# The engines' loops outside the attention written out, with constants for waits and slices

**Profiler page.** The page is one execution under the profiler, slowest core; times in us unless marked ns, Lnnn a source line. Parts: engine busy times, 40 slices in busy tenths (PEclk is TensorE's granted clock), DMA queues, the critical chain, the costliest instruction groups (busy, mean ns, idle before and its releaser), DMA issues. The chain is left out here.

```text
span 2784.3 us, 38616 instructions
## 1 busy us (share of the span) xinstructions
PE 2365.4 (85%) x12378; PEld 1217.4 (44%) x12379; DVE 1947.6 (70%) x4510; ACT 1507.8 (54%) x1980; POOL 471.0 (17%) x468
## 2 busy tenths in 40 slices
PE   6968599999946647999999999999999999678886
PEld 2558566666634422333333333333333333255554
DVE  4647633333328857888888878888888885388895
ACT  1113211111112222888888878888888889454552
POOL 0013121111143210000000000000000000177775
PEclk8975579999979875999999989999999999788898
DMA  5136301111143343133323313323331330277775
GB/s 175 68 112 216 107 27 45 45 43 45 43 109 106 136 135 51 32 59 61 52 39 60 61 31 60 61 43 49 60 57 38 57 60 25 73 222 220 240 209 172
DMA packets 126093, 243.85 MB, mean 88 GB/s; under 512 B 28902, under 2 KB 69350, under 8 KB 119562
## 3 DMA queue, kind: packets, MB, share of 16 engines
q1 hardware_dynamic: 88682, 147.77, 23.2%
q0 software_dynamic: 27056, 85.09, 10.5%
q10 hardware_dynamic: 10224, 9.31, 1.0%
HBM read 187.67 MB, written 53.37 MB: 87 GB/s over the span
## 5 line engine op out<-in xcount | busy, mean ns | idle before, releaser
L1571 DVE TENSOR_REDUCE t_peak<-t_mx_ps 128x2 f32<-128x1024 f32 (+1 forms) x896 | 936.5, 1069 | 196.7 <-PE t_mx_ps L1668 186.0
L1631 ACT ACTIVATE t_p<-t_sT_ps 128x1024 f32<-128x1024 f32 x1024 | 992.0, 1022 | 132.5 <-PE t_sT_ps L1693 132.4
L1668 PE MATMUL t_mx_ps<-t_k,t_q 48*128 48x512 f32 x1792 | 506.1, 444 | 87.1 <-DVE t_peak L1571 87.1
L1704 PE MATMUL t_pv_ps<-t_p,t_v 128*32 128x512 f32 x4096 | 549.8, 609 | 0.7 <-ACT t_p L1631 0.6
L1693 PE MATMUL t_sT_ps<-t_q,t_k 50*128 50x512 f32 x2048 | 489.0, 443 | 14.4 <-DMA t_q<-t_negT 10.0
L1693 PEld LDWEIGHTS t_sT_ps<-t_q,t_k 50*128 50x128 f32 x2048 | 206.3, 186 | 354.5 <-ACT t_p L1631 280.6
L1668 PEld LDWEIGHTS t_mx_ps<-t_k,t_q 48*128 48x128 f32 x1792 | 221.9, 190 | 304.3 <-DVE t_peak L1571 233.2
L1868 POOL DMA_INDIRECT p_Y<-in_L_table_dram,p_sl x256 | 258.8, 1011 | 232.7 <-DVE p_sl L1953 156.3
L1540 POOL COPY t_v<-v 128x256 f32<-128x256 f32 x32 | 12.7, 400 | 1219.5 <-PE t_pv_ps L1704 1219.5
L1035 DVE TENSOR_TENSOR e_fuse<-e_u_ps,e_silu 128x512 f32<-128x512 f32 x71 | 49.1, 692 | 207.0 <-PE e_u_ps L969 207.0
L1639 ACT ACTIVATE t_gain<-t_sT_ps 128x1024 f32<-128x1024 f32 x128 | 131.0, 1023 | 102.0 <-PE t_sT_ps L1668 102.0
(11 more groups left out here) (220 smaller groups left out, 2674.0 us busy)
## 6 DMA issues: line engine op xcount, KB each, us to landing
t_q<-qk_dram SPq DMA_DIRECT2D x192, 128.0 KB, 4.9
t_k<-qk_dram SPq DMA_DIRECT2D x192, 128.0 KB, 7.7
qk_dram<-c_parts SPq DMA_DIRECT2D x32, 512.0 KB, 3.9
ys_dram<-e_y ACTq DMA_DIRECT2D x71, 128.0 KB, 1.7
od_dram<-t_o SPq DMA_DIRECT2D x128, 64.0 KB
od<-od_dram SPq DMA_DIRECT2D x16, 512.0 KB, 6.3
t_kd<-kd_dram SPq DMA_DIRECT2D x192, 32.0 KB, 7.7
x_res<-in_L_attn_x_dram SPq DMA_DIRECT2D x1, 4096.0 KB, 20.9
```

The lines of the kernel that those rows point to most:

```text
L1571: nc.vector.reduce_max(peak[:, w, at:at + count], mx_ps[:, 0:2, :] if count == 2 else mx_ps[:, 2:3, :], AX.X).then_inc(mx_read, 1)
L1631: nc.scalar.activation(probs[:, kt % 2, hf * 1024:(hf + 1) * 1024].rearrange("p (j n) -> p j n", n=512), sT_ps[:, slot], ACT.Exp).then_inc ...
L1668: return nc.tensor.matmul(to, q[half:half + ROWS, u, m * P:(m + 1) * P], keys[half:half + ROWS, u], start=True, stop=True)
L1704: mm = nc.tensor.matmul(pv_ps[j * VW:(j + 1) * VW, :], v[:, u, kt, :], probs[:, kt % 2, j * 512:(j + 1) * 512], start=(kt == 0), stop=(kt ...
```

**Starting point.**

| what | value |
|---|---|
| time, median of 3 runs | 2777.82 us (2777.65 to 2779.14) |
| the profiled execution's own time | 2786.16 us |
| its span | 2784.3 us |
| instructions counted in it | 38616 |
| TensorE busy | 2365.4 us (85%) |
| VectorE busy | 1947.6 us (70%) |
| ScalarE busy | 1507.8 us (54%) |
| GpSimd busy | 471.0 us (17%) |
| product-key stage, 2380 to 2785 us | TensorE 299.78, VectorE 315.20, ScalarE 184.78, GpSimd 258.83 us busy |

**Task.**

```python
def _L0_attn_ref(x, Wq, bq, Wk, bk, Wv, bv, gamma, beta):      # linear attention, 16 heads of 16
    q, k, v = relu(x @ Wq.T + bq), relu(x @ Wk.T + bk), x @ Wv.T + bv
    kv, k_sum = einsum('bnhd,bnhp->bhdp', k, v), k.sum(axis=1)
    out = einsum('bnhd,bhdp->bnhp', q, kv) / maximum(einsum('bnhd,bhd->bnh', q, k_sum), 1e-6)
    return layernorm(out + x) * gamma + beta
def _L0_ffn_ref(x, ...):                                       # 8 experts of width 512, the best 2 per token
    weights, indices = top_k(softmax(x @ router), 2)           # weights go through a softmax again
    return sum over the 2 of weight * ((silu(x @ gating[e]) * (x @ up[e])) @ down[e])
def _L1_attn_ref(x, Wqkv, Wo):                                 # softmax attention, 16 heads of 16, with rope
    return softmax(q @ k.T * 16 ** -0.5) @ v @ Wo
def _L1_ffn_ref(x, w_q, keys, w_down, w_up):                   # product keys: 8 heads, 2 x 64 keys, 16384 rows
    sim = einsum('pbnhd,hkpd->pbnhk', x @ w_q, keys)           # the best row of each head
    h = gelu(x . w_down[indices]) * relu(scores)
    return einsum('bnhk,bnhkd->bnd', h, w_up[indices])
x = L0_attn_x                                                  # (2, 2048, 256) f32
for each of the two layers:
    sa, ca, ga, sb, cb, gb = split(silu(c) @ wmod)             # ga and gb kept at least 0.25 from zero
    x = x + ga * attn(layernorm(x) * (1 + ca) + sa)
    x = x + gb * ffn(layernorm(x) * (1 + cb) + sb)
return x
```

**Change tried.** Seventeen hardware loops become Python loops, so that every turn is written out with a constant for its number. Waits, slice addresses and counts of steps become constants with it. `wait_alone` puts out a single wait where its value is a constant. The tensor work, the transfers and their order stay. The experts' weight addresses are still read from memory into a register, since they hang on the data.

```diff
--- before.py
+++ after.py
@@ -66,6 +66,9 @@
 def wait_alone(eng, sem, value):
 
 
+    if isinstance(value, int):
+        eng.wait_ge(sem, value)
+        return
     r = eng.to_reg(value)
     eng.wait_ge(sem, 1)
     eng.wait_ge(sem, r)
@@ -228,7 +231,7 @@
                 sp.dma_start(bkv[:, D:2 * D], io["L0_attn_bv"].partition_broadcast(P)).then_inc(w_in, 16)
                 sp.nop().then_inc(h_out, 16)
                 sp.nop().then_inc(q_out, 16)
-                with sp.Fori(0, NG) as g:
+                for g in range(0, NG):
                     sp.wait_ge(h_ready, g + 1)
                     sp.dma_start(k.h_dram[bass.ts(g, GT), :].rearrange("(s p) d -> p s d", p=P), h[:]).then_inc(h_out, 16)
                     wait_alone(sp, q_ready, DC * (g + 1))
@@ -295,7 +298,7 @@
                 shift(0)
                 dve.wait_ge(w_in, W_IN)
 
-                with dve.Fori(0, NG - 1) as g:
+                for g in range(0, NG - 1):
                     o.turn(g, LN_STEPS, LN_STEPS)
                     statistics(g + 1)
                     tile(g, 0)
@@ -331,7 +334,7 @@
                 deviation(0)
                 turned(0)
                 act.wait_ge(w_in, W_IN)
-                with act.Fori(0, NG - 1) as g:
+                for g in range(0, NG - 1):
                     deviation(g + 1)
                     queries(g)
                     turned(g + 1)
@@ -394,7 +397,7 @@
                 pe.wait_ge(w_in, W_IN)
                 queries(0)
                 group(0, True)
-                with pe.Fori(1, NG - 1) as g:
+                for g in range(1, NG - 1):
                     group(g, True)
                 group(NG - 1, False)
 
@@ -484,7 +487,7 @@
                 load(0)
                 weights(0)
                 load(1)
-                with sp.Fori(2, NG) as g:
+                for g in range(2, NG):
                     load(g)
                     weights(g - 1)
                     store(g - 2)
@@ -511,7 +514,7 @@
                     nc.gpsimd.tensor_tensor(y[:], y[:], h[:], ALU.add).then_inc(h_used, 1)
 
                 base(0)
-                with pool.Fori(0, NG - 1) as g:
+                for g in range(0, NG - 1):
                     add_h(g)
                     base(g + 1)
                 add_h(NG - 1)
@@ -609,7 +612,7 @@
                 y_statistics(0)
                 deviation(oy, 0, 0)
                 group(0, True)
-                with dve.Fori(1, NG - 1) as g:
+                for g in range(1, NG - 1):
                     group(g, True)
                 group(NG - 1, False)
                 logits(NG - 1)
@@ -684,7 +687,7 @@
 
                 context(0)
                 context(1)
-                with pe.Fori(0, NG - 2) as g:
+                for g in range(0, NG - 2):
                     context(g + 2)
                     route(g)
                 route(NG - 2)
@@ -749,7 +752,7 @@
                         nc.gpsimd.tensor_tensor(at_tile[:, 2 * u + c], at_tile[:, 2 * u + c],
                                                 ids[:, bass.ds(g * G, G)].unsqueeze(2).to_broadcast([P, G, k.COLS]), ALU.mult).then_inc(numbered, 1)
 
-                with pool.Fori(0, NG // 2) as i:
+                for i in range(0, NG // 2):
                     for u in range(2):
                         number(i * 2 + u, u)
 
@@ -791,7 +794,7 @@
 
                 for u in range(2):
                     place_tokens(u, u, True)
-                with pe.Fori(1, NG // 2) as i:
+                for i in range(1, NG // 2):
                     for u in range(2):
                         place_tokens(i * 2 + u, u, False)
 
@@ -884,7 +887,7 @@
 
                 for u in range(2):
                     one_hot(u, u, True)
-                with dve.Fori(1, NG // 2) as i:
+                for i in range(1, NG // 2):
                     for u in range(2):
                         one_hot(i * 2 + u, u, False)
                 dve.wait_ge(hot_used, 2 * NG)
@@ -924,7 +927,7 @@
 
             for j in range(HEAD):
                 step(j, j % 2, j // 2)
-            with eng.Fori(0, (TILES - HEAD) // 2) as i:
+            for i in range(0, (TILES - HEAD) // 2):
                 for u in range(2):
                     w = (HEAD + u) % 2
                     step(i * 2 + (HEAD + u), w, i + (HEAD + u) // 2)
@@ -1135,7 +1138,7 @@
 
                 gather(0, 0)
                 gather(0, 1)
-                with pool.Fori(0, NG // 2 - 1) as i:
+                for i in range(0, NG // 2 - 1):
                     for u in range(2):
                         gather(i + 1, u)
 
@@ -1827,7 +1830,7 @@
             for u in range(G):
                 step(0, u)
                 ahead(0, u)
-            with eng.Fori(1, NG - 1) as g:
+            for g in range(1, NG - 1):
                 for u in range(G):
                     step(g, u)
                     ahead(g, u)
@@ -1846,7 +1849,7 @@
 
                 sp.wait_ge(at_ready, 1)
                 load_attended(k, sp, 1)
-                with sp.Fori(0, NG - 2) as g:
+                for g in range(0, NG - 2):
                     sp.wait_ge(at_ready, g + 2)
                     load_attended(k, sp, g + 2)
                     store(g)
```

**Forecast.** Only branches, register arithmetic and three-part waits that hold up the engine setting a stage's end were taken to count. Experts 2.5, last stage 4, norm and routing 1.5 sum to 8 us: 2770 us, range 2757 to 2781.

**Outcome.** Run time went down by 0.8%.

The kernel went from 2777.74 us to 2757.88 us (medians of four runs each), a ratio of 0.992 with a 95% interval of 0.9898 to 0.9941: 19.9 us less, where 8 were forecast.

What follows compares the result with a forecast made beforehand.

Steps and rivals of the forecast that it cites:

- The first projection gives nothing: First projection: TensorE's matmuls follow one another; the only gap, 0.39 us a group, waits for ScalarE's copy, so no gain.
- The attention is left alone: Attention: the change does not touch it, so no gain was counted there.
- The experts give 2.5 us: Experts: TensorE is packed; the jump back costs some 0.08 us per pair of tiles, for 34 pairs at most 2.5 us.
- The product-key stage gives 4 us, all at SyncE's jump: Last stage: between finish and next slab load, 0.7 us of SyncE's jump and computing goes, over six turns 4 us.
- the forecast 0.7: Last stage, SyncE: of 0.9 us between finish and transfer, besides the two issues, 0.7 us was expected to go per turn.
- GpSimd leaves little more: Last stage: 32 gathers of 1.01 + 0.30 us make 42 us of a 44.40 us group, so little more to gain.
- The norm and routing stages give 1.5 us: Norm and routing stages: writing out their loops should give 1.5 us together.
- Instruction fetches as the danger: Instruction queues: instructions now run once each, and new ones must arrive in a stage whose DMA engines are 0.74 busy.
- The rival: Some 40 more fetches stall engines on the path by 0.5 us each, 20 us against 8: 2790 us; chance of slower 0.09.

**Why the prediction was right in direction and too small.**

The measured outcome is 19.9 us less, from 2777.74 to 2757.88. Its main cause: loop jumps, register arithmetic and waits on registers stood on the path of two stages whose engines hand work round in a circle, and there every such piece counts once per group. In the product-key stage such pieces make 1.3 of the 2.4 us by which a group got shorter; in the norm stage of layer 0 a group fell by 0.76 us of 14.52. The product-key stage alone, written out, took 8.7 us off; everything else without it took 8.9 off, of which the norm stage makes 4.8 and the experts about 2.7 by the traces. Those parts make 16.2; the 3.7 us left over were traced to no stage and are within the interval of the whole, 16 to 28 us. With SyncE's loop of the product-key stage alone written out the kernel took 2771.22 us, 6.4 less than the kernel before in the same comparison.

- **The first projection gives nothing.** The forecast said that TensorE's queue of matmuls never runs dry there. Right: its stretch took 161.7 us before and 162.4 after, and its one gap per group stayed a wait for ScalarE.
- **The attention is left alone.** Not quite: 256 three-part waits of VectorE became single ones there. No idle time of VectorE followed them before, so the forecast didn't fail here.
- **The experts give 2.5 us.** Read from gate matmuls of 1.96 and 1.88 us in turn. Right: 64 of 71 tiles take 1.88 us after, and the stage took 425.7 us instead of 428.6. The sum was slightly off, though: 34 pairs at 0.08 us are 2.7, not "at most 2.5". With the whole change but the product-key stage it took 424.8.
- **The product-key stage gives 4 us, all at SyncE's jump.** This is the first step that failed, by its size. The jump's own share was right: in one group read, the way from a group's finish to the transfer fell from 1.66 to 0.99 us, as the forecast 0.7. But it was taken as the whole of the gain. A group fell from 44.97 to 42.57 us. VectorE's part of the circle gave 0.38 us and TensorE's address arithmetic before the product's matmuls 0.23, neither of which was counted. And the slab of attended values reached ScalarE about 1.2 us sooner after its issue: 8.9 to 9.5 us in the three kernels in which SyncE's loop is written out, 10.2 to 10.7 in the five in which it isn't; between the kernels before and after it is 0.7. Some 0.3 of the 1.2 can lie in the second of the two load issues: it starts 0.55 us after the first in either kind, but takes 0.7 to 1.0 us in the mean instead of 1.1 to 1.2. Why it does, and why the rest goes with SyncE's loop, was not isolated; no run moved the load against the table gathers that run beside it. Of the 2.4 us of a group some 0.4, most of it in the product, stay unassigned: the granted clock was 0.94 after and 0.91 before over these groups, and no run shows whether that is the reason.
- **GpSimd leaves little more.** The floor was right, the conclusion wrong. 32 gathers with their gaps make 41.4 us, and the shortest groups after are 41.26 us. But before, the groups were 3.6 us above that floor, so there was room for five times the 0.7 us that was forecast for one. With the whole stage written out 64% of its chain in the middle is the gathers, so more of the same should bring little there; no run tried.
- **The norm and routing stages give 1.5 us.** The second step that failed, by its size. Routing did give nothing (67.6 and 67.5 us). In the norm stage a group fell from 14.52 to 13.76 us, 4.8 us from its first group to its last. VectorE had gaps of 0.15 and 0.31 us in front of instructions that wait for VectorE's own results; with the stage's loops written out these gaps were gone and its way through three instructions fell from 4.06 to 3.65 us. The 1.5 had no row under it: nothing of this stage had been read.
- **Instruction fetches as the danger.** The rival had some 40 more fetches stall the engines by 0.5 us each. There were 47 more packets, and no stall that shows in a stage's time: the longest wait for nothing visible in front of a gather fell from 1.5 to 0.3 us.

The range of 2757 to 2781 us holds the measured time, at its very edge; the two terms that were too small, 4 for 8.7 us and 1.5 for 4.8, leave the sum at less than half of the 19.9.

**What to carry to other kernels.**

Before a loop is written out, look for a circle of engines: a stage in which one group's end releases the next group's load. In it, count the register arithmetic, branches and three-part waits of every engine in the circle, not the jump alone; here they were 1.3 us of a group of 45 in the product-key stage and 0.76 of 14.5 in the norm stage. Where one engine's queue is always full, as TensorE's in the projection and the experts, only what breaks its own queue counts, here nothing in the projection and 0.08 us per pair of tiles in the experts.

**What the runs showed of the hardware.**

- A hardware loop's turn, with the address of the next load, cost SyncE 0.5 us between two transfers, though its recorded register and branch instructions take only 0.03 to 0.05 us each: the 0.12 us behind the branch and the 0.03 to 0.05 us between the others make up the rest.
- The slab of attended values (two transfers of 512 KB) reached ScalarE 8.9 to 9.5 us after its issue in the mean where SyncE's loop was written out, and 10.2 to 10.7 where it wasn't. Single groups overlap: 7.6 to 10.7 and 9.7 to 11.6. The median from issue to landing was 5.7 to 5.8 us in the three kernels of the first kind, and 6.3 to 6.7 in the five of the second. The mechanism is open.
- The first of this load's two issues took 0.51 us with constant addresses where a store had just been issued, 0.36 where none had, and 0.37 with addresses from registers. The second one still started 0.55 us after the first in both kinds, since the register instructions between them were gone. In the mean it took 0.7 to 1.0 us with constants and 1.1 to 1.2 with registers.
- The 47 additional instruction packets (0.61 MB), some 22 of them in the experts (DMA share 0.15) and some 16 in the product-key stage (0.79), cost no stage time that the traces show.
